# The general way's code of VectorE and TensorE moved ahead of their usual code

**Trace summary.** The page is one execution under the profiler, slowest core; times in us unless marked ns, Lnnn a source line. Parts: engine busy times, 40 slices in busy tenths (PEclk is TensorE's granted clock), DMA queues, the critical chain, the costliest instruction groups (busy, mean ns, idle before and its releaser), DMA issues.

```text
span 263.7 us, 5787 instructions; the slowest of 8 cores (258.4 to 263.7 us)
## 1 busy us (share of the span) xinstructions
PE 227.2 (86%) x2131; PEld 180.7 (69%) x2131; DVE 196.8 (75%) x617; ACT 161.6 (61%) x434; POOL 105.9 (40%) x106
## 2 busy tenths in 40 slices
PE   0766999979999999999699993799918999999795
PEld 0435687868888887888577862786605888868664
DVE  3369659897888999999987963846994789726903
ACT  3243559869888888888759821489807422553210
POOL 0121219885784749676420005005970250240400
PEclk9996899999999999999989999599986999999957
DMA  7999552027201532122000004000000000000000
GB/s 148 261 240 286 173 61 82 0 82 199 60 25 30 167 104 66 42 62 61 2 4 0 4 1 127 4 1 0 2 1 0 0 0 4 0 2 0 2 0 20
DMA packets 7875, 15.33 MB, mean 58 GB/s; under 512 B 1440, under 2 KB 4768, under 8 KB 7840
## 3 DMA queue, kind: packets, MB, share of 16 engines
q1 hardware_dynamic: 7840, 14.89, 21.0%
HBM read 14.75 MB, written 0.13 MB: 56 GB/s over the span
## 4 chain that ended last, share of the span: by engine, by line
PE 56%; DVE 21%; ACT 8%; issue 7%; DMA 3%; POOL 3%; SPq 1%; POOLq 0%; DVEq 0%
PE psT L1554 9%; PE psOK L1493 8%; PE psOK L1501 7%; DVE arena L1293 5%; PE psOK L1568 5%; PE psS L1538 4%; PE psS L1751 4%; DMA arena<-wk 3%; PE psOK L1589 2%; DVE stat L935 2%; PE psT L1751 2%; PE psOK L1576 2%; PE psT L1470 1%; DVE arena L947 1%; ACT arena L733 1%
## 5 line engine op out<-in xcount | busy, mean ns | idle before, releaser
L733 ACT ACTIVATE arena<-arena 128x256 f32<-128x256 f32 x112 | 55.5, 501 | 0.7 <-DVE arena L1043 0.7
L1043 DVE CUSTOM_DVE_ANT_0 arena<-psS,arena 128x256 f32<-128x256 f32 x128 | 46.5, 419 | 3.8 <-issue 3.8
L531 POOL TENSOR_TENSOR cl<-arena,ch 128x1024 fp32r<-128x1024 f32 x8 | 20.8, 2602 | 41.4 <-DVE ch L989 41.4
L741 ACT COPY arena<-psT 128x512 f32<-128x512 f32 x64 | 33.8, 579 | 2.8 <-PE psT L1554 2.8
L1554 PE MATMUL psT<-cst,arena 128*128 128x128 f32 x256 | 34.2, 277 | 0.5 <-ACT arena L741 0.5
L1554 PEld LDWEIGHTS psT<-cst,arena 128*128 128x128 f32 x256 | 30.0, 142 | 3.1 <-ACT arena L741 0.8
L581 POOL TENSOR_TENSOR arena<-arena,cst 128x256 f32<-128x256 f32 x16 | 11.0, 689 | 39.2 <-DVE arena L1049 39.0
L1293 DVE SCALAR_TENSOR_TENSOR arena<-arena,vec 128x1024 f32<-128x1024 f32 x9 | 19.8, 2204 | 5.7 <-ACT arena L824 5.5
L1470 PE MATMUL psT<-cst,arena 128*128 128x128 f32 x32 | 7.1, 388 | 17.7 <-DVE arena L947 17.7
L1501 PE MATMUL psOK<-wvh,ch 128*128 128x256 f32 x64 | 20.0, 312 | 2.1 <-DVE KL L1026 2.1
L733 ACT ACTIVATION_READ_ACCUMULATOR arena<-arena 128x1 f32 x112 | 21.6, 193 | 0.0
(11 more groups left out here) (244 smaller groups left out, 592.0 us busy)
## 6 DMA issues: line engine op xcount, KB each, us to landing
arena<-ctx_tail SPq DMA_DIRECT2D x8, 512.0 KB, 4.1
win_then_head<-mask_head SPq DMA_DIRECT2D x8, 384.0 KB, 3.8
arena<-mask_tail SPq DMA_DIRECT2D x8, 256.0 KB, 6.3
X<-x SPq DMA_DIRECT2D x4, 256.0 KB, 6.7
win_then_head<-winT SPq DMA_DIRECT2D x1, 1024.0 KB, 12.9
arena<-wqkv SPq DMA_DIRECT2D x1, 768.0 KB, 4.5
late_weights<-woutT SPq DMA_DIRECT2D x1, 512.0 KB, 14.4
arena<-wq SPq DMA_DIRECT2D x1, 256.0 KB, 7.0
```

Of the source, the lines that this page charges most:

```text
L531: pool.tensor_tensor(cl[h][:, :, :], ctx_t[h], ch[h][:, :, :].bitcast(F32), ALU.subtract).then_inc(cl_ready, 1)
L733: act.activation(SM[g % 2][:, k, :], SM[g % 2][:, k, :], ACT.Exp, bias=least(g, k), scale=-1.0, accum_out=sums[:, g % 4, k:k + 1]).then_in ...
L741: act.copy(PT[g % 2][:, 2 * h:2 * h + 2].rearrange("p k t q -> p (k t q)"), psT[h][:, :]).then_inc(pt_ready, 1)
L1043: dve.tensor_tensor_reduce(SM[g % 2][:, k, :], ps_s[k][:, TAIL * (g % 2):TAIL * (g % 2) + TAIL], msk_b[s % 2][:, TAIL * j:TAIL * j + TAIL] ...
```

**Timings so far.**

- median of 3 runs: 263.93 us (263.33 to 265.19)
- span of the profiled execution, slowest core: 263.7 us
- spans of the 8 cores: 258.4 to 263.7 us
- busy share PE / DVE / ACT / POOL: 86% / 75% / 61% / 40%
- the chain that ended last, by engine: PE 56%, DVE 21%, ACT 8%, issue 7%, DMA 3%, POOL 3%
- mean granted TensorE clock, by core: 0.935 to 0.954
- instruction queues' DMA: 0.31 MB and 0.13 MB

**Computes.**

```python
x = x + _L0_xattn_ref(_layernorm(x), ctx_1024, ctx_1024, mask_BxSxS2_ik0, wq, bq, wk, bk, wv, bv, wo, bo)
x = x + _L0_attn_ref(_layernorm(x), W_in, conv_w, conv_b, W_x, A_log, D, W_out)
x = x + _L0_ffn_ref(_layernorm(x), g_info, W_qkv, W_proj, b_proj)
# x (16, 64, 256), ctx_1024 (16, 1024, 256), mask (16, 64, 1024); in the first layer:
scores = jnp.where(mask == 0, -1e9, Q @ K.T / sqrt(16)); attn = softmax(scores); out = (attn @ V) @ wo + bo
```

**Change tried.** On VectorE and on TensorE alone the block of the general way is written out first, at the head of the engine's stream. The stream begins with a jump over it to `<engine>_start`. At the test a conditional branch goes back to the general block if the flag is set; if not, its target `<engine>_rest` is the very next instruction. The general block ends with a jump to `<engine>_rest`. ScalarE, GpSimd and SyncE keep `If` as it was. No instruction on data is added, taken away or moved in the usual way's order.

```diff
+        def general_first(eng, name, general_way):
+
+            eng.br(f"{name}_start")
+            with nc.body(f"{name}_general", valid_engines=[eng.engine]):
+                general_way()
+                eng.br(f"{name}_rest")
+            nc.switch_bb(f"{name}_start")
+
+        def choose(eng, name, wanted):
+
+            eng.br_cond(wanted, on_true=f"{name}_general", on_false=f"{name}_rest")
+            nc.switch_bb(f"{name}_rest", parent=nc.cur_bb.parent)
+
...
         def _(dve):
             qg = vec[:, V_QG:V_QG + NC]
...
+            general_first(dve, "dve", general_way)
...
-            with dve.If(general > 0):
-                general_way()
+            choose(dve, "dve", general > 0)
             dve.wait_ge(ln_std_ready, 2 * NT)
             dve.reciprocal(rstd[:, :], std[:, :]).then_inc(ln_rstd, NT)
...
+            general_first(pe, "pe", general_way)
+
+            pe.wait_ge(cst_in, 32)
+            ln_transposes(0, XN, (0, 1))
...
-            with pe.If(general > 0):
-                general_way()
+            choose(pe, "pe", general > 0)
 
             pe.wait_ge(w3_in, W3_ALL)
             ln_transposes(1, XN2)
```

More of the change, by code:

```diff
@@ L929, in _, with general_way, g_context_high, g_kv_evac @@
             qg = vec[:, V_QG:V_QG + NC]
+            def general_way():
+                enter_general(dve)
+                dve.wait_ge(g_w_in, 32)
+                for hi, w in ((gwkh, gwk_s), (gwvh, gwv_s)):
+                    dve.tensor_copy(hi[:, :, :], w).then_inc(g_w_split, 1)
+                for k, (lo, hi, w) in enumerate(((gwkl, gwkh, gwk_s), (gwvl, gwvh, gwv_s))):
+                    dve.wait_ge(g_w_split, k + 1)
+                    dve.tensor_tensor(lo[:, :, :], w, hi[:, :, :].bitcast(F32), ALU.subtract).then_inc(g_w_split, 1)
+                def g_context_high(b, h):
+                    wait(dve, g_kv_mm, UNITS * (b - 1) + 6 + 2 * h if b > 0 else 0)
+                    dve.wait_ge(g_ctx_in[h], 16 * (b + 1))
+                    dve.tensor_copy(gch[h][:, :, :], gctx_t[h]).then_inc(g_ch_ready, 1)
+                def g_kv_evac(b, p):
+                    ps = bank[p % 4] if b == 0 else psK
+                    if p < 4:
+                        c, n = p // 2, p % 2
+                        cols = slice(HALF * n, HALF * n + HALF)
+                        dve.wait_ge(g_kh_ready, 4 * b + p + 1)
+                        dve.scalar_tensor_tensor(gKL[b % 2][:, c, cols], ps, vec[:, V_BK + c:V_BK + c + 1],
+                                                 gKH[b % 2][:, c, cols].bitcast(F32), ALU.add, ALU.subtract).then_inc(g_kv_ready, 1)
+                    else:
+                        j = 2 * (p - 4)
+                        dve.wait_ge(g_kv_mm, UNITS * b + p + 1)
+                        dve.tensor_copy(gV[b % 2][:, j:j + 2, :].rearrange("p k d -> p (k d)"), ps).then_inc(g_kv_ready, 1)
+                def g_masked(t):
+                    b = t // PAIRS
+                    dve.wait_ge(g_s_mm, t + 1)
+                    if t % PAIRS == 0:
+                        dve.wait_ge(g_msk_ready, b + 1)
+                    wait(dve, g_p_ready, t - 1)
+                    dve.memset(ggate[:, t % 4:t % 4 + 1], 0.0).then_inc(gate_step, 1)
+                    dve.tensor_tensor_reduce(gSM[t % 2], psS[t % 2][:, :], gmsk_b[b % 2], 1.0, 3.0e38, ALU.add, ALU.min,
+                                             gnmin[:, t % 4:t % 4 + 1]).then_inc(g_sm_ready, 1)
+                def g_inverse_sums(b):
+                    dve.wait_ge(g_p_ready, PAIRS * (b + 1))
+                    dve.reciprocal(grinv, gsums[:, b % 2, :]).then_inc(g_stat, 1)
+                    dve.wait_ge(g_stat, b + 1)
+                    dve.tensor_tensor(grl.rearrange("p c (g m) -> p (c g) m", g=4),
+                                      grinv.unsqueeze(2).broadcast_to([P, PAIRS, 32]),
+                                      pairsel.rearrange("p (g m) -> p g m", g=PAIRS), ALU.mult).then_inc(g_rl_ready, 1)
+                def g_extract(b):
+                    o = psO[:, 0:D].rearrange("p (c a q) -> p c a q", c=NC, a=2)
+                    dve.wait_ge(g_r_mm, b + 1)
+                    dve.tensor_scalar(ex1, o[:, :, 0, :], par_of[:, 0:1], None, ALU.mult).then_inc(g_ex_step, 1)
+                    dve.wait_ge(g_ex_step, 2 * b + 1)
+                    dve.scalar_tensor_tensor(ex2, o[:, :, 1, :], par_of[:, 1:2], ex1, ALU.mult, ALU.add).then_inc(g_ex_step, 1)
+                    dve.wait_ge(g_ex_step, 2 * b + 2)
+                    dve.tensor_tensor(ex3, ex2, psO[:, D:D + NC * S].rearrange("p (c q) -> p c q", c=NC),
+                                      ALU.mult).then_inc(g_o_read, 1)
+                    dve.wait_ge(g_o_read, b + 1)
+                    dve.tensor_tensor(OT[:, :, S * b:S * b + S], ex3,
+                                      vec[:, V_BV:V_BV + NC].unsqueeze(2).broadcast_to([P, NC, S]),
+                                      ALU.add).then_inc(g_ot_ready, 1)
+                g_context_high(0, 0)
+                g_context_high(0, 1)
+                for p in range(UNITS):
+                    g_kv_evac(0, p)
+                g_context_high(1, 0)
+                g_masked(0)
+                g_masked(1)
+                for t in range(B * PAIRS):
+                    b, p = t // PAIRS, t % PAIRS
+                    if p > 0:
+                        if b + 1 < B:
+                            g_kv_evac(b + 1, p - 1)
+                    elif b > 0:
+                        g_kv_evac(b, 7)
+                    if p == 0 and b + 1 < B:
+                        g_context_high(b + 1, 1)
+                    if p == 4 and b > 0:
+                        g_extract(b - 1)
+                    if t + 2 < B * PAIRS:
+                        g_masked(t + 2)
+                    if p == 6 and b + 2 < B:
+                        g_context_high(b + 2, 0)
+                    if p == 7:
+                        g_inverse_sums(b)
+                g_extract(B - 1)
+                for t in range(NT):
+                    dve.wait_ge(g_wo_mm, t + 1)
+                    dve.tensor_tensor(X1[:, t, :], X[:, t, :], psK[:, 0:D], ALU.add).then_inc(g_x1_ready, 1)
+                    dve.wait_ge(g_x1_ready, t + 1)
+                    dve.bn_stats(stat[:, t, :], X1[:, t, :]).then_inc(g_stat, 1)
+                    dve.wait_ge(g_stat, B + 2 * t + 1)
+                    dve.bn_aggr(mv[:, t, :], stat[:, t, :]).then_inc(g_stat, 1)
+                leave_general(dve)
@@ L1164, in _ @@
             add_last(NT - 1)
[L1166 to L1260, removed]
@@ L1472, in ln_transposes @@
                     mm.then_inc(xnt_mm, 1)
[L1474 to L1484, removed]
             def project_kv(u, c, n, ps, w_parts, x_parts, done):
@@ L1502, in project_kv, with general_way, g_kv_unit, g_scores @@
                 mm.then_inc(done, 1)
+            def general_way():
+                enter_general(pe)
+                def g_kv_unit(b, p):
+                    if p < 2:
+                        pe.wait_ge(g_cl_ready, 2 * b + p + 1)
+                    wait(pe, g_kv_ready, p - 3 if b == 0 else UNITS * b + p)
+                    project_kv(p, p // 2, p % 2, bank[p % 4] if b == 0 else psK, (gwkh, gwkl, gwvh, gwvl), (gch, gcl), g_kv_mm)
+                def g_scores(t):
+                    b, p = t // PAIRS, t % PAIRS
+                    c, rows = p // PG, slice(32 * (p % PG), 32 * (p % PG) + 32)
+                    pe.wait_ge(g_kv_ready, UNITS * b + 2 * c + 2)
+                    if t < 2:
+                        pe.wait_ge(g_kv_ready, UNITS)
+                    else:
+                        pe.wait_ge(g_sm_ready, t - 1)
+                    parts = ((QPH, gKH), (QPL, gKH), (QPH, gKL))
+                    for n in range(2):
+                        for k, (q, keys) in enumerate(parts):
+                            mm = pe.matmul(psS[t % 2][:, HALF * n:HALF * n + HALF],
+                                           q[rows, c, b, :, :].rearrange("p a q -> p (a q)"),
+                                           keys[b % 2][rows, c, HALF * n:HALF * n + HALF], start=(k == 0), stop=(k == len(parts) - 1))
+                    mm.then_inc(g_s_mm, 1)
+                def g_transposes(t):
+                    pe.wait_ge(g_p_ready, t + 1)
+                    for h in range(2):
+                        wait(pe, g_pt_ready, 2 * t + h - 1)
+                        for j in range(4):
+                            mm = pe.transpose(psT[h][:, P * j:P * j + P], gPR[t % 2][:, P * (4 * h + j):P * (4 * h + j + 1)], ident)
+                        mm.then_inc(g_t_mm, 1)
+                def g_weighted(t):
+                    p = t % PAIRS
+                    c = 1 if p < 4 else 0
+                    b = t // PAIRS - c
+                    if p % 4 == 0:
+                        pe.wait_ge(g_pt_ready, 2 * t)
+                    if p == 4:
+                        pe.wait_ge(g_kv_ready, UNITS * (b + 1))
+                        wait(pe, g_o_read, b)
```

(107 more changed lines are left out.)

**Forecast.** The prediction had the whole kernel hang on VectorE at the test. Gains of 4.0 us (gap) and 1.2 us (clock) made 5.2, less 0.2 for the start jump 5.0: 258.9 us, 256.8 to 261.6 in 8 cases of 10.

**Outcome.** Run time went down by 1.0%.

The changed kernel takes 261.42 us (261.23 to 262.0, 4 runs) against 264.02 us (263.33 to 265.19, 4 runs) on the same chip: ratio 0.990, 95% interval 0.9875 to 0.9926, so 2.0 to 3.3 us faster.

A forecast was written before the change was run, and what follows sets the result against it.

The forecast's parts named there:

- The gap at the test: VectorE, square root to reciprocal: of the 4.93 us wait, falling through gains 4.0 us, with 0.5 us left for the branch.
- TensorE's own jump hidden: TensorE at the test: its jump lies hidden in a 5.76 us wait that VectorE's first tiles end.
- A second gain of 1.2 us: TensorE's transposes behind the test: idle about 1.5 us instead of 5.76 keeps most of the clock, gaining about 1.2 us.
- The start: Head of VectorE's and TensorE's streams: the added jump costs 0.2 us, the rest absorbed by VectorE's idle time.
- The way to the other side: At the test: falling through still refetches, the 4.9 us stay, the start jump adds a microsecond: 264.9 us.

**Why the prediction was half right.**

The prediction had the kernel at 258.9 us (256.8 to 261.6); it took 261.42 us, 2.6 us less than before and not 5.0. The direction and the cause were right, the size was off by half. That the time still lies in the range, by 0.2 us, is owed to the width of the range and not to the sum.

**The gap at the test: right, and a little larger than forecast.** Main cause of the 2.6 us gained: before the change VectorE's reciprocal started 5.14 us (mean of the cores) after ScalarE's square root, 4.74 us of which was the taken jump over the general way; now it is 0.40 us. The prediction took 4.0 us for it, with 0.5 us left for the branch; the stage gave 4.74 us. That it is the distance of the jump, and not the layout's other effects or the branch as such, is shown by a kernel in which the usual way still jumps at the test, but over two instructions only: the gap was 0.40 us and the kernel took 0.986 of the time of the one before. With the jump at the start in place and the far jump at the test kept, the gap was 5.11 us and the time 1.0012 of before. The trace shows the code itself arriving in the gap. In the kernel before, on each of the eight cores, queue q14, which carries VectorE's instructions (with VectorE's code alone moved to the head it is the only instruction queue that moves packets in the first 8 us), moves one packet of 8 KB there. It starts 2.8 to 3.9 us after the square root's start, and the reciprocal follows 1.4 to 1.7 us after its end; the longest gap, 5.84 us, is on the core where the packet comes last. In the changed kernel, and with the short jump, no instruction packet moves between the square root and the reciprocal or within 3.9 us of the square root. DMA queues of core 1 (packets, MB, share of 16 engines), before from 160.5 to 165.3 us, then after from 158.6 to 163.4 us, where the instruction queues have no line (with TensorE's far jump alone kept at the test, q8 alone moves a packet in the 4 us behind the square root, so q8 is TensorE's):

```profile
q8 instruction: 1, 0.02, 1.5%
q14 instruction: 1, 0.01, 0.4%
```

```profile
q1 hardware_dynamic: 272, 0.79, 51.1%
```

The Trainium skill, Runtime: NRT & Kernel Launch, section Instruction fetch mechanics, says that a taken branch to code outside the engine's small sequential instruction window has to wait for that code to be fetched by DMA; by that rule, the traces agree: 5.1 us from the square root to the reciprocal with the far jump, 0.40 us with the near one.

**TensorE's own jump hidden: right.** With VectorE's code moved and TensorE's left alone, TensorE started its transposes 1.88 us after the square root in the mean, against 1.53 with both moved and 6.26 with neither. VectorE's move does nearly all the work.

**A second gain of 1.2 us, from TensorE's sixteen transposes behind the gap: the step that failed.** On core 1 before, VectorE's eight normalised tiles end at 168.25 us and the transposes at 170.11 us, at a granted clock of 0.50; the prediction had the clock kept after a shorter idle time, and the transposes ending 0.5 us behind the tiles. The last eight of them:

```profile
168.20 1.91 PE L1470 MATMUL psOK<-cst,arena 128*128 128x128 f32 x8
```

This rested on the assumption that no other engine would hold the short stretch back. GpSimd did. In the kernel before, its fills and copies run from 159.8 to 163.5 us on core 1, mostly inside VectorE's idle time (160.41 to 165.34 us):

```profile
159.80 0.29 POOL L635 COPY arena<-cst 128x128 f32<-128x128 f32 x1 [3.56 <-DVE X L1074]
...
160.82 0.96 POOL L641 MEMSET arena<- 32x128 f32 x4
161.84 1.04 POOL L643 COPY arena<-cst 128x1024 f32<-128x1024 f32 x1
...
163.43 0.09 POOL L649 MEMSET arena<- 5x1 f32 x1
```

Without the gap they run beside VectorE's eight normalised tiles, and these take 3.61 us instead of 2.67 (means). TensorE, which waits for them in pairs, idles 1.43 and then 0.86 us on core 3, and its granted clock falls to 0.50 for 3.4 us on every core (6.8 us before): the first 24 matmuls of the projection take 6.24 us instead of 5.90. Instead of 1.2 us gained, 0.49 us was lost up to the first matmul behind the transposes, and 0.34 us in those 24 matmuls. With GpSimd's fills held back until the tiles were done, and nothing else changed, the tiles took 2.67 us, the clock stayed at 1.00 although TensorE's first idle time was still 1.3 us, the 24 matmuls took 5.71 us, and from the square root to the end four cores (mean clock 0.953 or more) took 95.6 to 95.7 us, against 97.6 to 97.8 us on six cores of the changed kernel and 99.4 us on the other two: about 2.1 us. From the reciprocal to the first matmul behind the transposes these four took 3.46 us, against 4.56 us before the change: 1.1 us, close to the 1.2 us forecast. So the second gain is real, and it is GpSimd that kept it away. That TensorE's idle time is what lets the clock fall is shown too: with 13 more filler transposes ahead of the test, and VectorE's tiles still at 3.6 us, the clock stayed at 1.00 there. The Trainium skill, SBUF — State Buffer, section Who interferes with whom, says that VectorE and GpSimd share one pair of ports and that a tensor_scalar can need it; by that rule, the trace agrees: the eight tiles take 2.67 us alone and 3.6 us beside GpSimd.

**The start: one wait overlooked, the price open.** The prediction took 0.2 us for the jump at the start, and looked only at VectorE's slack. VectorE's slack did absorb most of VectorE's own delay (its first memset came 3 us later, its first statistics at 4.72 us in the mean instead of 4.26). What was not seen is that one of SyncE's issues grows from 0.47 to between 1.3 and 2.0 us at that moment, on all eight cores, so that the context and the weights are asked for a microsecond later. The square root comes 0.63 us later in the mean, but it lies anywhere from 157.0 to 160.5 us on the cores of the kernel before, so one trace of each does not tell this from scatter. And with the jump at the start alone the time rose by only 0.12% (-0.08% to +0.32%), that is by 0.3 us with an interval from -0.2 to +0.9 us, which holds the 0.2 us taken. The long issue is shown, its price is bounded and no more.

**The sum as measured:** -4.74 at the gap, +0.49 and +0.34 through GpSimd and the clock, +0.63 at the start, and about +0.15 further on make -3.13 us, but for rounding, in the mean span of the cores. The +0.63 is measured, but not shown to come from the jump. Two cores, 3 and 5, take 1.6 us longer than the other six from the square root to the end; their clock falls sooner near the end (0.65 and 0.50 from 245 to 250 us, against 0.71 to 0.81 on the others), and why is open. The time of the slowest core moved by 2.6 us, with an interval of 2.0 to 3.3.

**The way to the other side** that the prediction named, a branch that falls through and still waits for its code, did not come: the reciprocal starts 0.40 us after the square root on all eight cores.

**What to carry to other kernels.**

An "issue" wait of some microseconds right behind a conditional block that is not run was here the fetch of the code beyond it; look whether an instruction queue moves a packet in the wait, and put the block that is hardly ever run where the usual way does not have to jump far over it, on the engine that the others wait for first, and look which engine that is before moving the rest. Before counting on the microseconds that a closed gap gives, list what other engines did during the gap: that work now runs beside the critical one, and if it is fills and copies of GpSimd beside VectorE, let it wait for a semaphore (here about 2.1 us from the square root to the end, read from traces; the time of the whole kernel with it stays unmeasured). The jump has to be paid somewhere, and where it is paid, other engines' DMA issues may wait as well.

**What the runs showed of the hardware that was not expected.**

- A far jump on VectorE and TensorE at the start lengthens one of SyncE's DMA issues near 2 us from 0.47 to 1.3 to 2.0 us; with VectorE's jump alone it was 0.60 to 1.58 us. In the first 8 us the two instruction queues moved packets on all eight cores (2 each on core 3), and none before the change. The first packet of each queue starts at 1.7 to 2.3 us, and the long issue ends 0.2 to 0.4 us after the later of the two has ended; with VectorE's jump alone, 0.1 to 0.2 us after the first packet of its queue. That SyncE waits for its own code behind theirs, or for something both use, was not tried.
- The same kind of jump shows very differently on two engines: VectorE's held its reciprocal up by 4.7 us, TensorE's its transposes by 0.35 us (1.88 us after the square root in the mean, 1.53 us with no jump). The wait behind the packet is the same. With VectorE's code alone moved, TensorE's packet (queue q8, 16 KB) starts 0.5 to 1.0 us before the square root, and the transposes follow 1.6 us after its end on every core; VectorE's packet starts 2.8 to 3.9 us after the square root. So what differs is when the fetch starts. What sets that was not tried.
- Holding the clock up in one place moved the loss to another: with 13 more filler transposes the clock stayed at 1.00 after the test, the convolution was done 1.4 us sooner, and from 245 to 250 us the granted clock was 0.54 instead of 0.81 on core 4; from the square root to the end, nothing was gained (98.2 to 98.5 us, against 97.6 to 97.8 on six of the cores without them).
